# A graph attention kernel: 26 more products of constants on TensorE behind the first count

## What was changed

Behind the step `COUNT0` of the first round TensorE runs 26 more products of the constant `below` (128 x 128 by 128 x 256, bf16) into the unread part of a PSUM bank. They come in its order ahead of `TXD0`. The numbers in the table of steps are redrawn, nearly all from the second round on by 55 or 56, some of the first round by less or more; within each engine the order of the steps stays as it was.

```diff
 !COUNT0 1339;
-TXD0 1442 4619 10977 13455 19730 25372 32004 37806 43912 49884;
-TXD1 1522 4685 11021 13789 19888 26237 32596 38125 43956 50041;
+TXD0 1442 4619 11032 13511 19786 25427 32060 37862 43968 49939;
+TXD1 1522 4685 11076 13844 19943 26293 32652 38180 44012 50097;
 !COUNT1 1603;
...
-FILLERS = {(0, "TURNF"): 16, (0, "FOLD"): 5, (0, "TXD1"): 8, (8, "E1.F1"): 18, (9, "N1.T"): 36, (9, "E1.T9"): 5}
+FILLERS = {(0, 'TURNF'): 16, (0, 'FOLD'): 5, (0, 'TXD1'): 8, (8, 'E1.F1'): 18, (9, 'N1.T'): 36, (9, 'E1.T9'): 5, (0, 'COUNT0'): 26}
```

More of the change, by code:

```diff
@@ L27 @@
 !COUNT0 1339;
-TXD0 1442 4619 10977 13455 19730 25372 32004 37806 43912 49884;
-TXD1 1522 4685 11021 13789 19888 26237 32596 38125 43956 50041;
+TXD0 1442 4619 11032 13511 19786 25427 32060 37862 43968 49939;
+TXD1 1522 4685 11076 13844 19943 26293 32652 38180 44012 50097;
 !COUNT1 1603;
-TXD2 1705 5148 11549 15980 22464 28440 34516 40612 48310 50633;
+TXD2 1705 5148 11605 16036 22520 28496 34572 40667 48366 50688;
 !FOLD 1786;
 !COUNT2 1888;
-TXD3 1950 5466 11593 16024 22508 28868 34669 40765 48354 50951;
@@ L35 @@
[L35 to L38, removed]
+TXD3 1950 5466 11649 16080 22564 28924 34725 40821 48410 51007;
+Q0 1997 6141 11903 18328 24404 30533 36565 42075 48711 53804;
+TXS0 2383 5796 12291 18131 24316 30188 36264 42623 48667 54773;
+TXS1 2427 6415 12444 18284 24360 30445 36521 42667 48985 54817;
@@ L39 @@
+Q1 2471 6519 12488 18602 24678 30808 36839 42934 49029 55135;
 !COUNT3 2745;
-TXS2 2801 6420 13254 18820 24896 30434 37057 43276 49248 55627;
-Q2 2845 7330 12707 18864 24940 31026 37101 43320 49336 55353;
+TXS2 2801 6459 13309 18876 24952 30489 37113 43331 49303 55683;
+Q2 2845 7385 12762 18920 24996 31081 37157 43375 49391 55409;
 !COUNT4 3119;
-TXS3 3175 6738 13411 19139 25214 31413 37762 43594 49292 55784;
-K0 3219 6782 14113 19457 25690 31731 37850 44000 50085 56103;
+TXS3 3175 6794 13467 19194 25270 31468 37818 43649 49347 55840;
@@ L45 @@
+K0 3219 6838 14169 19512 25745 31786 37906 44056 50141 56158;
 !ROFF 3493;
[L46 to L49, removed]
+K1 3514 7112 14442 19987 26019 32104 38224 44330 50415 56432;
+K2 3798 7933 14716 20262 26337 32378 38498 44603 50732 56705;
+Q3 4072 7659 13036 19238 25471 31512 37431 43693 49666 55884;
@@ L50 @@
+K3 4345 8206 15077 20535 26611 32696 38772 44877 51331 56979;
 !BITS 4663;
[L51 to L80, removed]
@@ L81 @@
->N0.F19 64047;
->N0.B9 64147;
->N0.F29 64261
+S 4780 8759 15663 21368 27444 33529 39325 45710 51884 58133;
+V0 4864 9724 16404 22608 28540 34769 40865 46162 52926 58874;
+V1 5192 10287 16678 22882 28968 35043 41139 47135 53319 59425;
+V2 5510 10648 17061 23357 29242 35518 41500 47620 54276 59796;
+V3 5867 11330 17546 23829 29914 35990 42350 48092 54861 60070;
+O0 8480 13564 20809 26884 32970 39046 45151 51051 57341 61648;
+N1.T 8843 14989 21452 27527 33613 39698 45793 51968 57253 61172;
+O1 8931 13888 21088 27164 33250 39409 45430 51604 57730 62120;
@@ new lines @@
+N1.F1 9220 15361 22108 27904 34270 40076 46724 52624 57630 61473;
+O2 9321 15746 21540 27615 33701 39786 45881 52056 58217 62513;
+N1.F2 9620 15559 22306 28392 34468 40563 46922 52822 58029 62409;
+O3 10007 16124 21820 28005 33981 40176 46435 52336 58507 62803;
+<E0.T 10560 15461 22209 28294 34370 40466 46824 52725 58786;
+<E0.F1 10932 16960 22419 28823 34625 40720 47035 53219 59157;
+<E0.F2 11130 17354 23165 29613 35326 41883 47428 53612 59321;
+<E1.T 11234 17458 23269 29515 35430 41412 47532 53716 60453;
@@ L84 @@
+<E1.F1 11702 17829 23640 29726 35801 41784 47903 54088 60718;
+<N0.T 11810 17929 23741 29826 35902 41987 48004 54188 59708;
+<E1.F2 12187 18027 24212 30341 36417 42721 48563 54560 60989;
+<N0.F1 12344 18184 24112 30241 36317 42834 48463 54673 60353;
+<N0.F2 13363 19839 25323 31364 37714 43227 49993 55736 60551;
+>E0.T9 63082;
+>E0.B9 63180;
+>E0.F19 63293;
+>E1.B9 63393;
+>E0.F29 63506;
+>E1.T9 63610;
+>E1.F19 63792;
+>N0.T9 63892;
+>E1.F29 63990;
+>N0.F19 64103;
+>N0.B9 64203;
+>N0.F29 64316
 """,
@@ L85 @@
     "act": """
[L86 to L95, removed]
@@ L96 @@
-!HV 2913;
[L97 to L153, removed]
@@ L154 @@
-N0.ln2 14235 20715 26205 32217 38477 44417 50819 56334 61395 64897;
-E1.ln3 14255 20663 26509 32561 38389 44751 50878 56455 62135 65246;
-N0.rs2 14275 20889 26529 32521 38639 44732 50859 56367 61516 65071;
-N0.sq3 14453 21209 26753 32699 38820 45121 51210 56545 61742 65298;
-N0.ln3 14615 21364 26908 32854 38981 45471 51495 56920 61898 65453;
-E1.rs3 14635 20696 26549 32594 38962 45263 50911 56759 62168 65279;
-N0.rs3 14674 21553 27070 32887 39014 45633 51656 57082 62187 65486;
-<E1.z 15094 20747 26928 32955 39096 45491 51353 56940 62232;
@@ L162 @@
[L162 to L167, removed]
->N0.F19 64161
+!HQ 938;
+!HK 1147;
+TXD0 1546 4682 11096 13599 20018 25937 32124 37950 44234 50125;
+TXD1 1627 5301 11144 13999 20209 26624 32962 38465 44424 50368;
+TXD2 1810 5453 11668 16099 22626 28648 34753 40873 48430 50827;
+TXD3 2014 5783 11716 16147 22674 28987 34801 41303 48478 51070;
+TXS0 2446 6161 12650 18194 24379 30252 36473 42783 48731 55190;
@@ new lines @@
+TXS1 2495 6478 12796 18348 24636 30560 37122 42852 49055 55554;
+Q0 2544 6576 12197 18723 24847 30846 36859 42369 49246 54641;
+TXS2 2865 6527 13373 19100 25262 31227 37219 43524 49393 55764;
+!HV 2913;
+TXS3 3239 6857 13530 19258 25719 31532 37882 43713 49643 55955;
+Q1 3288 6906 12897 19052 25670 31178 37170 43593 49744 55486;
+!HO 3431;
+Q2 3641 7943 13121 19901 25767 31848 37718 43781 49793 56341;
+Q3 4365 8011 13667 19950 25889 31896 38241 44043 50659 56442;
+N1.seed 5200 14047 20471 25985 32172 38140 44492 50416 57412 61470;
@@ new lines @@
+S 5349 9184 16196 21921 27812 34036 39858 46180 52760 58758;
+LN 5595 9485 16538 22167 28454 34288 40511 46432 53122 59078;
+XP 5730 9620 16673 22431 28716 34700 40678 46625 53502 59318;
+V0 6209 10306 17056 23448 29536 35502 41833 47757 54059 60150;
+V1 6277 10783 17490 23811 30179 36373 42308 47952 54400 60528;
+V2 6954 11865 18960 25015 30793 37069 43290 49340 56004 60864;
+V3 7585 12844 19449 25836 31723 37564 43991 49692 56762 61302;
+N1.ln1 7870 12718 19998 26674 32596 38513 44735 50807 56490 60299;
@@ new lines @@
+N1.rs1 7903 12751 20399 26707 32669 38714 44768 50895 56743 60509;
+N0.ln1 7923 15433 22894 28696 33829 40658 46984 52673 57682 63005;
+N0.rs1 7991 15806 23081 28789 34405 41351 47146 53174 57844 63046;
+N1.norm 8645 13715 20964 27319 33294 39293 45385 51570 56834 61018;
+N1.T 8907 15053 21628 27684 33901 39762 45857 52351 57316 61354;
+E0.sq1 9310 14350 21466 27542 33687 39962 45953 52015 58118 62647;
+E0.ln1 9465 14651 21869 27780 33849 40117 46108 52299 58273 62802;
+N1.F1 9536 15471 22219 28015 34380 40485 46834 52735 57863 62262;
@@ new lines @@
+E0.rs1 9673 14710 21902 27922 33882 40150 46141 52332 58435 62835;
+N1.sq 9890 16299 22722 28808 34869 40968 47486 53193 58293 62855;
+<E0.norm 10033 15291 22025 28140 34146 40202 46290 52471 58617;
+E1.sq1 10385 16847 22483 28505 34558 40731 47004 52864 59129 63242;
+<E0.seed 10527 16746 22960 29055 35090 41733 47244 53401 58881;
+N1.ln2 10628 16726 23061 29035 35024 41129 47641 53381 58455 63026;
+<E0.T 10648 15710 22272 28358 34434 40562 46888 53006 58982;
+E1.ln1 10744 17109 22864 28769 34849 40947 47166 53102 59298 63404;
@@ new lines @@
+N1.rs2 10764 17781 23429 29349 35483 41713 48269 53934 58862 63384;
+E1.rs1 10836 17155 22915 29156 35070 41110 47199 53362 59513 63449;
+<E1.norm 10901 17207 23100 29208 35200 41162 47345 53555 60009;
+<E0.F1 11042 17129 22934 29369 35044 40921 47218 53336 59272;
+N1.sq3 11192 18480 24428 30321 35993 41891 48779 54161 59371 64055;
+<E1.T 11334 17543 23333 29589 35555 41476 47662 53838 60600;
+N1.ln3 11430 18940 24591 30476 36453 42832 48934 54479 59633 64242;
+N0.norm 11450 17348 23501 29395 35341 41572 47810 53696 58475 63469;
@@ new lines @@
+N1.rs3 11592 19012 24685 30541 36907 43505 49604 54986 59796 64410;
+<E1.seed 11764 17800 23863 29802 35866 42540 48309 53953 60917;
+<E1.F1 11918 17939 23785 30057 35966 42514 48147 54452 60838;
+<N0.T 11944 17993 23964 30083 36154 42418 48173 54304 60203;
+E0.sq 12040 17639 23642 29914 35690 42641 48004 54499 59653 63770;
+E0.ln2 12245 17965 24570 30301 35846 42901 48289 55005 59815 63938;
+N1.z 12265 19760 25120 31037 38553 43830 49841 55623 59867 64791;
+<N0.seed 12407 18623 24895 30609 37617 43036 48955 55070 59533;
@@ new lines @@
+E1.sq 12507 18797 24704 30894 36927 43148 49104 54811 61590 64267;
+E0.rs2 12699 18243 24996 30496 36135 42969 48409 55051 59848 64197;
+<N0.F1 12770 18772 24611 30516 36427 42944 49315 55025 60463;
+E0.sq3 12946 19306 25528 31581 37267 43363 49442 55343 60319 64429;
+E0.ln3 13101 20418 25816 31796 37430 43573 49623 55534 60489 64592;
+E0.rs3 13169 20451 26086 31829 37930 43762 50173 55603 60581 64933;
+E0.z 13221 20576 26423 32292 38733 44282 50226 56199 60696 64985;
+E1.ln2 13579 19032 25068 31776 37410 43343 49295 54966 61746 64572;
@@ new lines @@
+E1.rs2 13647 19149 25101 31945 37766 43971 49584 55171 61779 64612;
```

(215 more changed lines are left out.)

## What the kernel has to compute

```python
q = (h @ Wq).reshape(n, H, DK); k = (h @ Wk).reshape(n, H, DK); v = (h @ Wv).reshape(n, H, DK)
e = einsum('ehd,ehd->eh', k[src], q[dst]) / sqrt(DK)
m = segment_max(e, dst); ex = exp(e - m[dst]); z = segment_sum(ex, dst)
a = segment_sum((ex / z[dst])[:, :, None] * v[src], dst).reshape(n, DM)
x = layernorm(h + a @ Wo, ln1_g, ln1_b)
f = relu(x @ W1 + b1) @ W2 + b2
out = layernorm(h + layernorm(x + f, ln2_g, ln2_b))
```

## The kernel as it stood

| | before |
|---|---|
| median of the runs | 673.39 us |
| profiled execution, its own time | 672.18 us |
| span of the profile | 670.5 us |
| TensorE busy | 637.1 us (95%) |
| VectorE busy | 552.4 us (82%) |
| ScalarE busy | 498.2 us (74%) |
| GpSimd busy | 400.0 us (60%) |
| mean granted clock of TensorE | 0.983 |

### One profiled run, no edit

How to read it: one execution, slowest core, us unless ns; L and a number is a source line. 1 busy time by engine, 2 the same in 40 slices (tenths; PEclk the granted TensorE clock), 3 DMA queues, 4 the chain that set the end, 5 groups by cost and what they waited for, 6 DMA issues and landing times.

```text
span 670.5 us, 10813 instructions
## 1 busy us (share of the span) xinstructions
PE 637.1 (95%) x3550; PEld 489.6 (73%) x3550; DVE 552.4 (82%) x1211; ACT 498.2 (74%) x1203; POOL 400.0 (60%) x363
## 2 busy tenths in 40 slices
PE   3989999999999999999999999999999999999980
PEld 2877877777777777777777787778787777777740
DVE  5937968877897898788979878997888799699884
ACT  3323347985877978888779688796987798699884
POOL 8566271665636675767678556567565853856515
PEclk9989999999999999999999999999999999999995
DMA  7873136544644592576463736454774653366553
GB/s 240 213 173 95 55 108 111 154 140 108 157 81 150 156 168 93 172 132 137 132 178 89 152 105 173 110 138 125 168 160 153 179 83 78 109 140 171 153 91 127
DMA packets 38801, 91.48 MB, mean 136 GB/s; under 512 B 9394, under 2 KB 10690, under 8 KB 38746
## 3 DMA queue, kind: packets, MB, share of 16 engines
q0 software_dynamic: 31536, 82.79, 49.7%
q1 hardware_dynamic: 7210, 8.01, 4.6%
HBM read 71.20 MB, written 20.99 MB: 138 GB/s over the span
## 4 chain that ended last, share of the span: by engine, by line
PE 85%; ACT 5%; DMA 3%; POOL 2%; issue 2%; DVE 2%; SPq 1%; POOLq 0%; DVEq 0%; ACTq 0%
PE pP L1137 61%; PE pF L1271 6%; PE pS L1263 5%; PE pT L1234 5%; PE pT L1197 5%; ACT squares L735 2%; DMA x_rows<-in_L_gnn_Wo_dram 1%; PE pS L1207 1%; SPq L544 1%; PE pS L1283 1%; ACT rows L800 1%; POOL xd L575 1%; DMA xs<-in_x_dram,first_src 1%; ACT nT L779 1%; DMA x_rows<-in_x_dram,node_idx 1%
## 5 line engine op out<-in xcount | busy, mean ns | idle before, releaser
L735 ACT ACTIVATE squares<-rows,sums 125x512 bf16<-125x512 f32 x200 | 142.3, 715 | 27.8 <-DVE rows L1091 13.8
L575 POOL DMA_INDIRECT x_rows<-in_x_dram,node_idx x40 | 48.0, 1200 | 70.5 <-DVE rows L1091 50.2
L575 POOL DMA_INDIRECT x_rows<-in_x_dram,edge_idx x40 | 46.9, 1173 | 52.1 <-DVE rows L1091 28.6
L657 POOL DMA_DIRECT2D x_rows<-in_L_gnn_ln_b_dram x40 | 52.7, 1469 | 30.4 <-DVE rows L1003 12.1
L1137 PE MATMUL pP<-wo_hi,aT_hi 128*125 128x512 f32 x160 | 65.9, 412 | 0.0
L1137 PE MATMUL pP<-xTs_hi,wk_hi 128*128 128x500 f32 x160 | 63.9, 399 | 1.8 <-ACT q L720 1.8
L1137 PE MATMUL pP<-xTs_hi,wv_hi 128*128 128x500 f32 x160 | 64.9, 405 | 0.0
L1137 PE MATMUL pP<-xTd_hi,wq_hi 128*128 128x500 f32 x160 | 64.3, 402 | 0.2 <-DVE xTd_lo L941 0.2
L1137 PE MATMUL pP<-xTs_hi,wk_lo 128*128 128x500 f32 x160 | 63.4, 396 | 0.0
L1137 PE MATMUL pP<-wo_lo,aT_hi 128*125 128x512 f32 x160 | 63.1, 394 | 0.0
L575 POOL DMA_INDIRECT xd<-in_x_dram,dst_idx x36 | 49.5, 1376 | 22.5 <-PE pT L1197 12.6
(11 more groups left out here) (190 smaller groups left out, 1713.6 us busy)
## 6 DMA issues: line engine op xcount, KB each, us to landing
x_rows<-in_L_gnn_ln_b_dram POOLq DMA_DIRECT2D x40, 512.0 KB, 6.8
...
x_rows<-in_x_dram,node_idx POOLq DMA_INDIRECT x40, 3.6
edge_idx<-fill_nodes,fill_idx POOLq DMA_INDIRECT x40
```

Source lines behind the costliest of these rows:

```text
L575: pool.indirect_dma_start(rows, None, x, bass.IndirectOffsetOnAxis(ap=table[:, column:column + 1].bitcast(U32), axis=0), bounds_check=N - ...
L657: pool.dma_start(xr_wide[n], bass.AP(tensor=be2.tensor, offset=be2.offset, ap=[[0, P], [0, 2], [1, D]]), accum_op=ALU.add).then_inc(s[f"be ...
L735: ins = act.activation(squares[:, t, :], w[n][:, t, :], ACT.Square, scale=-float(D), bias=sums[c][n][:, t:t + 1], accum_out=sq[c][n][:, t: ...
```

## Expected

TensorE was busy 95% of the span, but the last weight's load and split bounded the stretch near 40 us. Gains there lengthen a wait: sum 0 us, -0.5 or +0.5 us from DMA traffic; 673.2 us forecast, range 670.0 to 675.6 us.

## Timing with the edit

The kernel needs nearly the same time, 0.32% less.

The first measurement gave 670.29 us against 673.41 us (six runs each): ratio 0.9968, 95% interval 0.9953 to 0.9983. The same kernel measured a second time, on another occasion, gave 672.48 us against 672.42 us: ratio 0.9988, interval 0.9966 to 1.0009. The time lies within 1%.

A forecast was written before the change was run, and what follows sets the result against it.

The forecast's parts named there:

- The change stays far within 1%, and the weight's load sets the pace near 40 us.: Whole kernel: within 1% at chance 0.94; last weight lands at 39.52 us, ScalarE splits it, then reads out a product.
- What TensorE gains before 40 us only lengthens the wait.: TensorE, out of free banks, waits 1.79 us up to 42.25 us; earlier gains lengthen this, so the sum is 0 us.
- The products run 0.11 us apart, 2.9 us in all, as the clock was up when the hole began.: TensorE behind the first count: 26 unread products take about 2.9 us, filling just the idle time; mean clock there 0.90.
- the hole: TensorE's 2.85 us idle behind the first count, waiting for gathered destination rows until their transposes start at 16.35 us.
- The clock then holds and the turn of the destination rows, eight transposes, takes half of its 1.93 us.: TensorE near 17 us: the clock does not fall, and the eight transposes take about half of 1.93 us.
- gain of up to 1 us on TensorE: Won near 17 us from faster transposes; ScalarE and VectorE casts see about half, and hardly any reaches the end.
- If the products run slow, the late turn costs time: 1.79 us of slack used up and 0.9 us on top, 674.3 us.: Strongest way to slower: products 0.21 us apart take 5.5 us, about 0.9 us stays; slower by over 1% had chance 0.04.
- slack of 1.79 us: TensorE's wait up to 42.25 us, expected to take most of the late turn's delay if the products run slow.
- the 2.7 us of lateness: How late the turn of the destination rows would come if the products ran 0.21 us apart, 5.5 us in all.

## Looking back

### Why the prediction was right on the size and wrong on the way

The main cause: in the traces the kernel's time is set by when a TensorE product near 45 us starts (Q3, a product of the destination rows with Wq), and in the kernel before that hangs on a wait for the load of the last weight and on the half clock behind the wait. ScalarE splits that weight before it reads out the product whose bank TensorE needs, and in all six traces where TensorE waited, or nearly did, it went on 2.71 or 2.72 us after that split began. The 26 products run far ahead of this, from 13 us on, and two executions of the kernel with them (after) were traced. In the one, the second trace, where they ran at the full clock, TensorE came early and waited longer, and Q3 was not sooner. In the other, the first trace, where they ran mostly at the half clock, TensorE came 1.3 us late, the wait and the half clock behind it were gone, and Q3 started 2.25 us sooner.

Nine traces show the first part of this. The time without work on TensorE ahead of the product behind that wait, the clock, the start of Q3, the span, and what remains:

| kernel | wait near 42 us | clock 43 to 46 us | Q3 starts | span | span less start |
|---|---|---|---|---|---|
| before | 1.79 us | 0.51 | 46.63 | 670.5 | 623.9 |
| after, first trace | none | 1.00 | 44.38 | 668.6 | 624.2 |
| after, second trace | 3.10 us | 0.51 | 47.12 | 671.1 | 624.0 |
| 14 products | 2.65 us | 0.62 | 46.35 | 670.5 | 624.2 |
| 42 products | 0.18 us | 1.00 | 44.55 | 668.4 | 623.9 |
| turn held for a load | 0.1 us | 1.00 | 46.01 | 669.6 | 623.6 |
| two gathers held | 1.60 us | 1.00 | 44.77 | 668.5 | 623.7 |
| before, weight's split moved | none | 1.00 | 42.08 | 665.7 | 623.6 |
| after, weight's split moved | none | 1.00 | 42.56 | 666.4 | 623.8 |

Held turn: no products, but TensorE's first turn also waits for the load of a vector. Held gathers: no products, but the third and fourth gather of the second round are issued only once the last weight has landed. Split moved: ScalarE splits the weight behind the read-out.

From the start of that product on all nine take 623.6 to 624.2 us. With ScalarE's split of the last weight moved behind a read-out, and no product added, the wait and the half clock were gone and the kernel took 667.64 us (ratio 0.9935); with the 26 products on top it took 669.46 us. So the products by themselves cost 1.8 us: 0.5 us in five of ten runs and 2.6 us in the others.

Point by point:

- *The change stays far within 1%, and the weight's load sets the pace near 40 us.* Right. The prediction had 673.2 us, and the measurements gave 670.29 us and 672.48 us. Moving the split of the weight was worth 4.9 us, some 0.9 us of it from a gather that landed sooner in that trace; the change was worth 3.1 us at most.
- *What TensorE gains before 40 us only lengthens the wait.* Right, where there was such a gain: with 14 products TensorE came 1.0 us sooner to the products of 38 us, the wait grew from 1.79 to 2.65 us, and the time was the same, 672.54 us against 672.51 us. In the second trace of after TensorE came there 0.67 us sooner and the wait grew to 3.10 us, the rest of that because the weight landed 0.64 us later.
- *The products run 0.11 us apart, 2.9 us in all, as the clock was up when the hole began.* Wrong as a certainty. One trace of after has them 0.19 us apart on average (4.97 us), the other 0.11 us (3.01 us). The mean clock of 0.90 in the hole told of the execution that was profiled, not of every one. The two clusters of the kernel with products and the moved split, 2 us apart, half of ten runs in each, suggest that both courses are common.
- *The clock then holds and the turn of the destination rows, eight transposes, takes half of its 1.93 us.* Right, 1.02 us in both traces. Of the gain of up to 1 us on TensorE 0.67 us was left at 38 us in the trace with the fast products, and it was worth nothing in the end.
- *If the products run slow, the late turn costs time: 1.79 us of slack used up and 0.9 us on top, 674.3 us.* This is the step that failed, in its sign. In the first trace the products did run slow, TensorE came 1.3 us late to the products of 38 us, and that execution took 670.29 us, not 674.3 us. Two terms were mis-sized. The wait was counted as slack of 1.79 us and nothing more, but the half clock behind it costs another 1.5 us, seen as the difference of 4.38 us and 2.86 us for the same twelve products. And the 2.7 us of lateness did not arrive: the products took 4.97 and not 5.5 us and the turn was 1.8 us late; the turn then ran at the full clock, so that the first low part on VectorE was 1.3 us late (19.39 against 18.10 us), and that much was left at 38 us. A third thing was not in the prediction: in that trace the weight landed 1.7 us sooner.
- *Why lateness pays.* A TensorE that comes later has next to no idle stretch there, and in no trace with 0.18 us of wait or less did the clock fall behind it. 42 products made it late at the full clock: 0.18 us of wait, clock 1.00, 671.20 us (ratio 0.9975, interval 0.9956 to 0.9994). Holding the turn for another load, with no product, also took all but 0.1 us of the wait away, with the weight landing at 40.4 us; its time, 671.67 us (0.9969 to 1.0010), leaves open whether that is a gain.

That the first measurement of after drew mostly the late course, five of its six runs being at 670.2 to 670.7 us, and the second one mostly the other, is inferred from the two traces and the clusters; single runs without a trace don't show it. It fits that the slower five runs of the kernel with the products and the moved split, where the wait is out of the way, took 670.13 to 670.38 us.

What took the wait away in the first trace of after stays open, as two things came together there. TensorE was 1.3 us late, and the weight landed 1.7 us sooner than in the kernel before (37.8 us against 39.5 us). With the weight as before, TensorE would still have waited some 0.6 us (the read-out ready at 42.25 us as before, the product due at 41.6 us). With the early weight and TensorE on time only 0.1 us would have been left (ready at 40.55 us, due at 40.46 us). Lateness alone is shown to do it by the 42 products and the held turn; that it, and not the early weight, made the gain of the first measurement is not shown. In the other traces the weight landed between 39.0 and 40.7 us, whatever the kernel, and why it came early in that one stays open too.

The Trainium skill, page "TensorE: Matmul & The Clock Gate", Part 1, says that matmuls of N columns start N / 1.2 GHz apart while the array is cold (at the half clock) and N / 2.4 GHz and some 2.5 ns apart when it is warm. For the 256 columns here that gives, as an estimate from the page, 213 and 109 ns, and the traces agree: 0.21 us for the first sixteen products, 0.11 us for the 26 in the second trace of after. The same part of the page says that how many of a kernel's first matmuls are cold changes from run to run, and the traces agree: the same 26 products were mostly slow in one execution and fast in another.
